# Alternating the PSUM page of the attention-times-V groups in a transformer block

### What does this kernel compute?

```python
xn = _layernorm(x, axis=-1)
x = x + attn(xn) + ffn(xn)
# attn: 16 heads of 64, over 2048 tokens
qkv = jnp.einsum('bsd,ed->bse', x, qkv_w) + qkv_b
scores = jnp.einsum('bhqe,bhke->bhqk', q, k) * scale
attn = jax.nn.softmax(scores, axis=-1)
out = jnp.einsum('bhqk,bhke->bhqe', attn, v)
out = jnp.einsum('bsd,ed->bse', out, proj_w) + proj_b
# ffn: 8 experts, every one computed for every token, weighted by comb (top 2)
h = jax.nn.gelu(jnp.einsum('btd,edf->ebtf', x, w1) + b1[:, None, None, :], approximate=False)
y = jnp.einsum('ebtf,efd->ebtd', h, w2) + b2[:, None, None, :]
output = jnp.einsum('ebtd,bte->btd', y, comb)
```

### Which lines change?

The group of 128 queries number `gq` of head `h01` of the pair takes page 2 for even `gq` and page 3 for odd `gq`, for both heads. Before, head 0 had page 2 and head 1 had page 3. The term `2 * h01` is even, so it doesn't change the page.

```diff
                 exp_ready = tmax(*exp_toks[h01])
                 for qt in range(QC // 128):
                     gq = qc * (QC // 128) + qt
-                    page = 2 + h01
+                    page = 2 + (gq + 2 * h01) % 2
                     deps = tmax(exp_ready, v_ready, pdeps(page, 0),
                                 aot_free[ring] if (h01 == 0 and qc == 0 and qt == 0)
                                 else None)
```

### What does the profiler show before the change?

How to read it: one execution, slowest core, us unless ns; L and a number is a source line. 1 busy time by engine, 2 the same in 40 slices (tenths; PEclk the granted TensorE clock), 3 DMA queues, 4 the chain that set the end, 5 groups by cost and what they waited for, 6 DMA issues and landing times.

```text
span 6478.2 us, 68756 instructions; the slowest of 8 cores (6417.4 to 6478.2 us)
## 1 busy us (share of the span) xinstructions
PE 5326.2 (82%) x24976; PEld 2346.5 (36%) x24976; DVE 1871.1 (29%) x3355; ACT 1500.1 (23%) x2678; POOL 8.9 (0%) x20
## 2 busy tenths in 40 slices
PE   3566767666676668999999999998999999999997
PEld 1222323223232233344444444444444344444443
DVE  2334252432514331222222222223222222222222
ACT  3232413324142243121121121120221120220220
POOL 0000000000000000000000000000000000000000
PEclk9756556565665658899999999999999899999998
DMA  2000000000000002443443444445443444444444
GB/s 83 7 1 7 1 7 7 1 7 1 7 7 1 4 1 91 128 144 125 138 155 127 146 143 136 144 137 169 143 153 125 128 139 133 143 149 130 143 150 143
DMA packets 162586, 583.55 MB, mean 90 GB/s; under 512 B 18754, under 2 KB 18882, under 8 KB 162258
## 3 DMA queue, kind: packets, MB, share of 16 engines
q1 hardware_dynamic: 159954, 570.76, 27.6%
q0 software_dynamic: 2304, 8.39, 0.3%
HBM read 570.69 MB, written 8.39 MB: 89 GB/s over the span
## 4 chain that ended last, share of the span: by engine, by line
PE 68%; DMA 13%; DVE 8%; issue 7%; ACT 3%; DVEq 0%; SPq 0%; ACTq 0%; POOL 0%; POOLq 0%
PE pg L216 67%; DMA stg<-w 11%; DVE mqparts L466 3%; ACT attnT L229 2%; DVE w2bf L209 1%; DVE aot L546 1%; DVE mqbf L478 1%; DVE cols L475 1%; DVE w1bf L209 1%; DVE cols L543 1%; PE pg L484 1%; DMA y<-fout 0%; DVEq L89 0%; PE pg L222 0%; DMA stg<-wqk 0%
## 5 line engine op out<-in xcount | busy, mean ns | idle before, releaser
L216 PE MATMUL pg<-xnT,w1bf 128*128 128x512 bf16 x8192 | 1846.3, 389 | 189.6 <-DVE w1bf L209 186.8
L216 PE MATMUL pg<-h_sb,w2bf 128*128 128x512 bf16 x8192 | 1826.6, 386 | 29.0 <-DVE ysc L737 28.8
L229 ACT ACTIVATE h_sb<-pg,b1r_sb 128x512 bf16<-128x512 f32 x1024 | 703.7, 687 | 2445.4 <-PE pg L216 2445.4
L216 PEld LDWEIGHTS pg<-xnT,w1bf 128*128 128x128 bf16 x8192 | 815.7, 100 | 1217.5 <-issue 308.4
L216 PEld LDWEIGHTS pg<-h_sb,w2bf 128*128 128x128 bf16 x8192 | 810.2, 99 | 1041.9 <-issue 206.7
L209 DVE CAST w1bf<-stg 128x1024 bf16<-128x1024 f32 x512 | 355.2, 694 | 1376.0 <-DMA stg<-w 1376.0
L466 DVE TENSOR_REDUCE mqparts<-pg 128x1 f32<-128x1024 f32 x512 | 591.2, 1218 | 366.3 <-PE pg L216 366.3
L209 DVE CAST w2bf<-stg 128x1024 bf16<-128x1024 f32 x512 | 355.4, 694 | 992.8 <-DMA stg<-w 992.8
L229 ACT ACTIVATE attnT<-pg 128x512 bf16<-128x512 f32 x1024 | 505.6, 768 | 321.9 <-PE pg L216 321.8
L216 PE MATMUL pg<-qh,kh 65*128 65x512 bf16 x1024 | 458.8, 618 | 0.7
L216 PE MATMUL pg<-kh,qh 64*128 64x512 bf16 x1024 | 446.1, 612 | 7.4 <-ACT kh L229 7.4
(11 more groups left out here) (66 smaller groups left out, 906.2 us busy)
## 6 DMA issues: line engine op xcount, KB each, us to landing
stg<-w SPq DMA_DIRECT2D x1024, 512.0 KB, 4.0
xring<-x SPq DMA_DIRECT2D x16, 512.0 KB, 3.3
stg<-wqk SPq DMA_DIRECT2D x32, 256.0 KB, 2.9
fxr<-x SPq DMA_DIRECT2D x16, 512.0 KB, 5.2
y<-fout POOLq DMA_DIRECT2D x16, 512.0 KB, 4.9
stg<-wv SPq DMA_DIRECT2D x8, 512.0 KB, 4.5
stg<-proj SPq DMA_DIRECT2D x8, 512.0 KB, 4.3
b1r_sb<-b1r SPq DMA_DIRECT2D x1, 128.0 KB
```

Of the source, the lines that this page charges most:

```text
L216: e.matmul(o, l, r, start=s, stop=t),
L229: e.activation(o, i, f, bias=bi, scale=sc, accum_out=a),
```

### What were the times without the change?

| | before |
|---|---|
| two timed runs, us | 6556.9, 7078.88 |
| the profiled execution, its own time, us | 6479.69 |
| its span on the slowest core, us | 6478.2 |
| TensorE matmuls, busy share of the span | 82% |
| VectorE, busy | 29% |
| ScalarE, busy | 23% |
| matmuls of attention times V, busy, and TensorE idle before them, us | 260.7 and 218.5 |
| of that idle time, released by the scaling on VectorE, us | 158.8 |

### Did it help?

The kernel now needs 2.9% less time.

| | before | after |
|---|---|---|
| median of all timed runs, us | 6606.61 (10 runs) | 6428.18 (11 runs) |
| lowest, us | 6506.04 | 6332.32 |
| ratio, 95% interval | | 0.9705 [0.9664, 0.9745] |
| the profiled execution, its own time, us | 6479.69 | 6308.48 |
| its span on the slowest core, us | 6478.2 | 6306.9 |

The change makes the kernel 2.95% faster. The medians hold executions in which part of the chip ran at a lower clock, and the ratio leaves these out. The last row of the table is summed from the timeline: from the first matmul of a stage's groups to the next other matmul.

What follows compares the result with a forecast made beforehand. TensorE, working in order and waiting for VectorE, was taken as the bound where the change acts. 192 waits at 0.97 us give 186 us, about 180 us after fast groups; from 6556.9 us that makes 6380 us, range 6270 to 6640 us.

Steps and rivals of the forecast that it cites:

- The main cause: Attention-times-V groups on TensorE: each but a head's first waits for VectorE to read the shared page, 192 waits, 158.8 us.
- The price of one wait: Attention-times-V groups: 1.85 us per group with the wait, 0.88 us without; 0.97 us gained per wait, times 192 = 186 us.
- The alternate page hides the eviction: Attention-times-V groups: eviction done 0.81 us after a group's end, the group between takes 0.88 us, so it is just hidden.
- the forecast 0.7 us: Attention-times-V groups at up to twice the pace: the eviction shows again, pairs 0.44 + 0.97 us, 0.7 us per group.
- The mis-sized step: the clock: Attention stage: a denser TensorE may lift the clock, counted as nothing; groups already running fast leave about 180 of 186 us.
- The other part of that step: Score matmuls in the attention stage: already near the exponentials' pace, so nothing counted for a higher clock.
- The path to the end: After each stage's groups: the next scores follow in order on TensorE, so the whole gain moves the end.
- The strongest way to slower: Expert stage, about 3560 us: lost granted clock, 8% more time, +285 against -180 us, about 6660 us; over 2% slower 0.04.
- The time: Whole kernel: likeliest 6380 us from the lower timed run, 6556.9 us; range 6270 to 6640 us; over 2% faster 0.74.

Runs made afterwards that it cites:

- the second trace of the changed kernel: The changed kernel run again without any edit, on another chip beside the kernel before; ratio 0.9638, interval 0.959 to 0.9686.

### Why was the prediction right, and which step of it was mis-sized?

**The main cause.** The kernel is faster because TensorE no longer stands still while VectorE reads the page. Before, each group of 16 matmuls waited for the reciprocal and scaling of the group before it: 192 waits, 158.8 us on the scaling. After the change 19 waits of 3.8 us on the scaling and 16 of 5.0 us on the reciprocal remain, and the 32 stages of eight groups take 220.0 us in place of 421.5 us, 201 of the 216 us by which the attention stage ends earlier. With the pages alternating but the wait put back, the 32 stages took 421.6 us: the whole gain was gone. With the change made for one head only, half the waits, they took 328.7 us, 92.8 us less, and a stage that took 9.81 us in place of 12.82 us stood at the granted clock 0.52.

**The price of one wait was right.** The prediction took it from the place where the head changes: a group costs 1.85 us with the wait and 0.88 us without, 0.97 us saved. With the pages alternating for one head alone it was 92.8 / 96 = 0.97 us per wait.

**The alternate page hides the eviction, and only just.** The prediction put 0.81 us of eviction against 0.88 us of the next group. At the low clock the groups do run unbroken. Where the clock is high, a pair takes 1.47 us (1161.83 to 1163.30), 0.73 us per group, as the forecast 0.7 us says. The rest of the eviction shows there as idle times of 0.27 us.

**The mis-sized step: the clock.** "I count nothing for it", said the prediction of the clock, and it even took 6 us off (186 to 180 us) for groups that run fast already in the kernel before. Both were wrong. In the kernel before, the groups stood at the granted clock 0.50: all of the 32 stages took 12.8 us or more, and the slices of 0.6 and 0.7 got their value from other parts of the attention stage. And in the changed kernel the clock rises within the stage, from 0.50 to 1.00, so that the mean of the attention stage goes from 0.56 to 0.63. With all the waits left in place and 12 extra matmuls filling each, the clock rose alike (mean 0.65) and the attention stage ended 75 us earlier. The clock alone is a gain then, a third of the 216 us when only the filling is added. On top of the removed waits it adds less, because fast groups run into the eviction again: with the waits filled, the higher clock took the period of a group from 1.85 to 1.45 us, and on alternating pages only from 0.88 to 0.73 us. It adds 216 - 186 = 30 us, an estimate that takes 0.97 us for each of the 192 waits. About 15 us of it lie in the stages (201 - 186) and about as much outside them: from the start of each matmul to the start of the next, the q and k projections from 400 us on sum to 244.4 us in place of 253.0 us, the transposes of the attention result to 14.7 us in place of 18.0 us, and the scores to 515.1 us in place of 518.4 us. The other part of that step held: the exponentials set the pace of the scores, and the time from the end of one stage to the start of the next is 16.16 us before (1254.10 to 1270.26) and 16.03 us after (1186.89 to 1202.92).

The Trainium skill, "TensorE: Matmul & The Clock Gate", section "What's actually happening", has it that the default state is throttled and that activity releases the throttle. The kernel with filled waits agrees: it has the same needed matmuls in the same order, extra ones between them, and the clock went from 0.50 to 1.00 in the stage. The Trainium skill, "TensorE: Matmul & The Clock Gate", section "Loop structure matters more than you think", says that copying a result out of PSUM does not break TensorE's warmth when the next matmuls follow immediately. This case's traces agree: in the changed kernel they followed at once, and the clock rose and stayed at 1.00 beside the evictions. In the kernel before they waited 0.81 us, and the stage never left 0.50.

**The path to the end was right.** The prediction had the next scores follow in order, so that a shorter stage moves the end. The order of the matmuls on TensorE is unchanged, and the 201 us gained in the stages arrived whole at the end of the attention stage, which came 216 us earlier.

**The strongest way to slower did not come.** The prediction named a loss of granted clock in the expert stage, up to 285 us, on 22 slices or 3560 us. The line of the granted clock has 25 slices of 0.8 and more, about 4050 us, with the output projection in them, so by its own 8% it would have been some 320 us. What follows the attention stage lasted 3980 to 4041 us before and 4012 to 4086 us after in the first two traces, 29 us more on the mean of the cores, and the quickest timed runs differ by 174 us (6506.04 to 6332.32) where the attention stage gained 216 us. But the kernel with filled waits, whose TensorE was the busiest in the attention stage, had the shortest remainder of all, 3960 to 3975 us, and on another chip the quickest runs of the two kernels differ by 224 us (6439.24 to 6215.25). So no price of the denser stage is shown, though one of some 30 us in single executions isn't ruled out. The remainder differs by tens of us from core to core and from execution to execution at the clock that each is granted, as the slices of 0.8 among those of 0.9 in the changed kernel's expert stage show.

**The time.** 6380 us was reckoned from the lower of two runs, and 6428.18 us is the median of all eleven runs, from 6332.32 to 6839.92 us. The forecast relative gain, about 180 us or 2.7%, is to be set beside 2.95% and, on the second chip, 3.6%. That the first two lie so near is partly luck: the attention stage gained 216 us and not 180, and in the first two traces what follows it took 29 us more.

### What carries over to other kernels?

When TensorE and the engine that evicts take turns on one page, find a place in the same trace where two groups already lie on different pages: the difference of the two periods, times the number of waits, is the gain at that clock, and here it was right to 1% for half of the waits. Compare the eviction with one group's matmuls: two pages are enough as long as the eviction is the shorter, and at twice the clock it may no longer be. And where TensorE is granted 0.50 beside short regular waits, reckon a second gain from the clock once they go, but not the sum of the two.

The two places used in turn here are halves of two different pages. The Trainium skill, "PSUM — Partial Sum Buffer", section "PSUM bank collisions raise a hardware error", says that TensorE writing and VectorE reading one bank in the same 32 partitions at once collide even at different columns; by that, the second place has to lie in another bank, as these groups fill all 128 partitions. No run here shows that; two column ranges within one half page were not tried.

### What did the runs show of the hardware beyond expectation?

Useless matmuls can pay: 2304 extra ones of 65 columns each (192 times 12) made the attention stage 75 us shorter, because the clock rose from 0.50 to 1.00 within the stage: a group and its filling, 28 matmuls, then took 1.01 us in place of 1.70 us. They gained nothing as long as the clock stayed at 0.50: the period was 1.85 us with them and without.

The clock that one kernel is granted in the attention stage can also differ between the cores of one execution. In the second trace of the changed kernel four cores ended it at 2220 to 2224 us and four at 2270 to 2279 us, with the same instructions. The mean granted clock of the attention stage was 0.59 to 0.60 on the late cores and 0.63 on the others. Some 15 us were lost before the first group of attention times V, and 29 us on a late core against one on time in the q and k projections from 400 us on. Their matmuls had a median of 435 ns on a late core and 379 ns on one that was on time.
